# Rotary tables and temporaries in 16 instead of 32 bits, in an attention and mixture-of-experts layer

### What is the reference?

```python
def rope(x, freq):
    xf = x.astype(jnp.float32)
    x1 = xf[..., 0::2]
    x2 = xf[..., 1::2]
    cos = jnp.cos(freq)[None, :, None, :]
    sin = jnp.sin(freq)[None, :, None, :]
    r1 = x1 * cos - x2 * sin
    r2 = x1 * sin + x2 * cos
    out = jnp.stack([r1, r2], axis=-1).reshape(x.shape)
    return out.astype(x.dtype)
...
xn = _layernorm(x, axis=-1)
s = _L0_attn_ref(xn, qw, kw, vw, ow)     # Q, K, V; rope(Q), rope(K); causal softmax; @ ow
g = _silu(_L0_ffn_ref(xn, Wg, We, be))   # top 2 of 8 experts, softmax of their two gates
x = x + s * g
```

### What does the change do?

Both tables are made, stored and loaded in float16. The products of the rotation (four on VectorE, two buffers used twice on GpSimd) are held in float16, so that all twelve operations of a tile read and write float16. Order, engines, waits and the number of instructions stay as they are.

```diff
-    cos_h = nc.dram_tensor("c_cos", [S, 512], F32, kind="ExternalInput").ap()
-    sin_h = nc.dram_tensor("c_sin", [S, 512], F32, kind="ExternalInput").ap()
+    cos_h = nc.dram_tensor("c_cos", [S, 512], F16, kind="ExternalInput").ap()
+    sin_h = nc.dram_tensor("c_sin", [S, 512], F16, kind="ExternalInput").ap()
...
-        cosb = [c32(AR2, 49152, 1024), c32(AR2, 53248, 1024)]
+        cosb = [c16(AR2, 49152, 1024), c16(AR2, 51200, 1024)]
...
-        rt = [c32(AR2, 78336 + 2048 * i, 512) for i in range(4)]
-        pt = [c32(AR2, 86528 + 2048 * i, 512) for i in range(2)]
+        rt = [c16(AR2, 78336 + 1024 * i, 512) for i in range(4)]
+        pt = [c16(AR2, 86528 + 1024 * i, 512) for i in range(2)]
...
-    cos = np.tile(np.cos(fr), (1, NH)).astype(np.float32)
-    sin = np.tile(np.sin(fr), (1, NH)).astype(np.float32)
+    cos = np.tile(np.cos(fr), (1, NH)).astype(np.float16)
+    sin = np.tile(np.sin(fr), (1, NH)).astype(np.float16)
```

### Where does the old version spend its time?

One profiled execution on the slowest core, in us unless ns is written; L12 is line 12 of the kernel. 1 busy time (PEld: TensorE's weight loads), 2 busy tenths in 40 slices (PEclk: granted clock), 3 DMA queues, 4 the chain that ended last, 5 costly groups with the idle time before them and its releaser, 6 DMA issues.

```text
span 3451.1 us, 30266 instructions; the slowest of 8 cores (3412.8 to 3451.1 us)
## 1 busy us (share of the span) xinstructions
PE 2242.7 (65%) x9976; PEld 835.8 (24%) x9976; DVE 1044.2 (30%) x1529; ACT 965.3 (28%) x1373; POOL 537.5 (16%) x575
## 2 busy tenths in 40 slices
PE   2343443434357399699789789727777771777777
PEld 1111111111124144244334334301112120111212
DVE  2323323333334344234234334303212120321212
ACT  2111111212121200200100100024575751457585
POOL 1323223232334000000000000012111111211110
PEclk9665666766677599899899889957788885778888
DMA  3113544333111353363264154072021007202100
GB/s 102 55 37 69 87 70 80 61 67 74 55 47 56 57 90 49 67 102 52 53 105 63 44 100 77 29 167 61 1 62 49 1 15 158 61 1 61 49 0 25
DMA packets 380486, 212.34 MB, mean 62 GB/s; under 512 B 342944, under 2 KB 342944, under 8 KB 379824
## 3 DMA queue, kind: packets, MB, share of 16 engines
q1 hardware_dynamic: 365552, 142.76, 20.3%
q0 software_dynamic: 14784, 67.66, 8.5%
HBM read 92.67 MB, written 67.37 MB: 46 GB/s over the span
## 4 chain that ended last, share of the span: by engine, by line
PE 52%; POOL 11%; ACT 11%; issue 7%; SPq 6%; DMA 6%; DVE 5%; POOLq 0%; DVEq 0%; ACTq 0%
PE PA L657 13%; PE PB L657 13%; ACT AR L841 7%; SPq L237 6%; PE PV L760 5%; PE PA L413 5%; POOL AR L852 4%; PE PA L886 4%; PE PC L413 4%; DMA AR<-x_c 4%; PE PB L413 3%; PE PA L831 2%; PE PB L831 2%; ACT AR L770 1%; POOL AR L473 1%
## 5 line engine op out<-in xcount | busy, mean ns | idle before, releaser
L657 PE MATMUL PA<-AR 128*128 128x512 f16 x2048 | 472.6, 385 | 18.8 <-DMA AR<-we 18.8
L657 PE MATMUL PB<-AR 128*128 128x512 f16 x2048 | 462.9, 379 | 0.0
L760 PE MATMUL PV<-AR 128*128 128x512 f16 (+6 forms) x1280 | 417.4, 417 | 67.5 <-POOL AR L852 67.2
L356 PE MATMUL PV<-idn,AR 128*128 128x128 f16 x256 | 49.7, 254 | 603.3 <-DVE AR L367 581.0
L841 ACT ACTIVATE AR<-PA 128x1024 f16<-128x1024 f32 x320 | 303.3, 948 | 250.6 <-PE PA L831 248.2
L831 PE MATMUL PA<-AR 64*128 64x512 f16 x640 | 148.3, 455 | 295.8 <-ACT AR L841 144.1
L667 DVE SCALAR_TENSOR_TENSOR AR<-PA,wm,AR 128x512 f32<-128x512 f32 x256 | 192.1, 750 | 414.2 <-PE PA L657 222.3
L841 ACT ACTIVATE AR<-PB 128x1024 f16<-128x1024 f32 (+1 forms) x320 | 276.6, 864 | 90.5 <-PE PB L831 88.5
L852 POOL TENSOR_TENSOR AR<-AR,tri 128x256 f16<-128x256 f16 x256 | 170.7, 667 | 819.5 <-ACT AR L841 795.7
L657 PEld LDWEIGHTS PA<-AR 128*128 128x128 f16 x2048 | 202.7, 99 | 268.6 <-issue 33.3
L667 DVE SCALAR_TENSOR_TENSOR AR<-PB,wm,AR 128x512 f32<-128x512 f32 x256 | 192.1, 750 | 249.3 <-PE PB L657 230.8
(11 more groups left out here) (99 smaller groups left out, 2136.8 us busy)
## 6 DMA issues: line engine op xcount, KB each, us to landing
we<-we POOLq DMA_DIRECT2D x8, 2048.0 KB, 23.9
out_c<-AR SPq DMA_DIRECT2D x8, 2048.0 KB, 9.0
v_sp<-AR POOLq DMA_DIRECT2D x32, 264.0 KB, 4.7
AR<-v_sp POOLq DMA_DIRECT2D x2, 4224.0 KB, 25.7
AR<-x_c POOLq DMA_DIRECT2D x32, 256.0 KB, 5.4
AR<-c_cos SPq DMA_DIRECT2D x32, 256.0 KB, 3.3
AR<-c_sin SPq DMA_DIRECT2D x32, 256.0 KB, 4.5
q_sp<-AR SPq DMA_DIRECT2D x32, 256.0 KB, 2.5
```

The costliest lines, as they stand in the source:

```text
L356: W("tensor", lambda e, q=q, c=c, bp=bp: e.transpose(tp16[bp][:, :], xcn16[q][:, c * 128:(c + 1) * 128], idn[:, :]), waits=[("eV", tok[("x ...
L657: sl=slots[ib], half=half: e.matmul(PG[:, 512 * ib:512 * ib + 512], lhs, sl[:, c * D + half * 512: c * D + (half + 1) * 512], start=(c == ...
L760: nkc=nkc, p2=p2, mw=mw: e.matmul(PV2[0:mw, 512 * p2 + w0:512 * p2 + 512], v_sb[:, kc * VF + h * VW:kc * VF + h * VW + mw], expb3[sbk][:, ...
```

### What were the times without the change?

| | |
|---|---|
| time, median of 3 (lowest to highest) | 3473.27 us (3451.63 to 3624.8) |
| profiled execution | 3452.62 us, span 3451.1 us |
| spans of the 8 cores | 3412.8 to 3451.1 us |
| busy share of the span | PE 65%, DVE 30%, ACT 28%, POOL 16% |
| 0 to 600 us: busy PE, DVE, ACT, POOL | 221.84, 191.13, 114.03, 169.44 us |
| 600 to 1150 us: busy PE, DVE, ACT, POOL | 261.40, 196.89, 100.25, 182.75 us |
| granted TensorE clock: 0 to 1150, 1250 to 2310, 2310 to 3451 us | 0.70, 0.90, 0.79 of full |
| cosine, sine tile, 256 KB each: issue to landing | 3.3, 4.5 us |
| x tile, 256 KB: issue to landing | 5.4 us (median) |

### What was predicted before the run?

No engine is full in the first stage; a ring through GpSimd's rotation and the x load sets its pace. 25 turns x 1.8 us (1.3 GpSimd, 0.5 transfers) = 45 us off some 3455 us: 3410 us, within 3370 to 3460.

### What happened to the run time?

The kernel now needs 2.3% less time.

The changed kernel takes 3374.07 us (median), the kernel before 3460.12 us in the same series. The ratio is 0.9772, with a 95% interval of 0.9726 to 0.9817: 0.0228 x 3460 = 79 us less. Of every kernel here some executions take longer, with half of the cores at a lower granted clock, and the ratios leave these out while the medians count them, which is why the medians lie 86 us apart. The median of their spans went from 3434.2 to 3342.7 us.

The account below looks back on a forecast made before the run.

Parts of the forecast that it names:

- The likeliest case named: Whole kernel: the time changes by no more than 2% either way; chance 0.66.
- the sum: First stage: 25 turns x 1.8 us = 45 us off some 3455 us; later stages untouched.
- the ring: First stage: x load behind GpSimd's K rotation, then reduction, projections, evictions, next rotation; 36.83 us a turn, 25 turns.
- What counts is GpSimd: First stage, K rotation: six narrower GpSimd operations take about 8.0 instead of 9.3 us busy, 1.3 us less a turn.
- the comparison of about 1.6 us: GpSimd: 512 elements with 32-bit operands, about 1.6 us, set against the mask's all-16-bit multiply, 667 ns for 256.
- the 1.33 us derived from it: GpSimd's K rotation: at most 1.33 us for 512 16-bit elements, from the mask's 667 ns for 256.
- A faster VectorE crowds GpSimd off: First-stage rotations: faster VectorE crowds GpSimd off shared memory, ring keeps 36.8 us; 3455 us stays; no separate chance given.
- VectorE's gain is off the path, and the last tiles don't pay: First stage: VectorE ends before GpSimd and waits for the transfer; only 25 of 32 tiles pay the ring.
- The tables' transfers: First stage: halved and started earlier, they get out of the x transfer's way; estimated 0.5 us a turn.

### Why was the prediction right, and where its reasons were wrong?

The prediction said 3410 us within 3370 to 3460, by 45 us of gain. 3374.07 us were measured, 79 us of gain (ratio 0.9772): the direction and the range held, the latter by 4 us, and the gain was about three quarters larger than said. The likeliest case named, a change within 2% (0.66), is neither met nor excluded by a gain of 2.3% whose interval goes from 1.8 to 2.7%. Most of the sum's size rests on a term that was right by luck, as shown below.

**The main cause.** VectorE's operations of the Q rotation became 16-bit throughout, and an undisturbed one of 512 elements fell from 692 to 425 ns. VectorE and GpSimd run their rotations side by side and take turns, operation by operation, so the waiting that is part of GpSimd's operations became shorter by the same 0.27 us (four of the six fell by 0.26 to 0.27 us; the subtraction fell by 0.09 us and the addition, which now has nothing beside it, by 0.37 us). GpSimd's rotation lies in the ring that sets the pace of the first stage, in which each tile's rotation waits for a chain that starts behind the rotation before it. The number that shows it: with VectorE's products alone put back to 32 bits most of the gain is gone (ratio 0.9956, interval 0.9929 to 0.9982), and with GpSimd's products alone put back nearly all of it stays (0.9789, interval 0.9759 to 0.9819). And in the kernel before, all 32-bit, with the two rotations put one behind the other, GpSimd's six operations took 7.57 instead of 9.70 us.

**The ring was read rightly.** The x load stands on GpSimd's queue behind the rotation of K, and the sum over x, the transposes, the projection and the next rotation wait behind it, 25 times. One turn of this ring, from one tile's rotation on GpSimd to the next one's, fell from 34.8 to 31.8 us on the mean. The proof that GpSimd's end counts in them: in the kernel before, all 32-bit, with VectorE's rotation held back until GpSimd's had ended, VectorE ended 3.2 us later than before, GpSimd 2.1 us earlier, and the time fell by 1.1% (ratio 0.9893, interval 0.9848 to 0.9939).

**"What counts is GpSimd", by 1.3 us a turn for its narrower operands: the size was nearly right, the reason false.** GpSimd's six operations fell from 9.70 to 8.17 us, 1.5 us. But undisturbed, GpSimd's multiplication of two 16-bit tensors takes 1.15 us whether it writes 16 or 32 bits, and its subtraction 1.15 us from 16-bit and 1.26 us from 32-bit inputs. Its own width is worth 0.23 us of the 1.5; 1.3 us came from VectorE: with GpSimd's products alone back in 32 bits its six operations took 8.39 us, and with VectorE's alone back 9.46 us. The step that failed was the comparison of about 1.6 us, measured beside a working VectorE, with 667 ns for 256 elements, measured in attention, where VectorE is at rest most of the time. That the 1.33 us derived from it is close to the 1.33 to 1.40 us of three of the changed kernel's four multiplications is luck: undisturbed they take 1.15 us, and the rest is waiting for VectorE. The prediction saw the same effect on VectorE (692 ns alone, 1650 ns beside GpSimd) and didn't ask what it does to the other side. The Trainium skill, page "SBUF — State Buffer", section "SBUF: two separate sides", says that a VectorE operation with two inputs in SBUF and a GpSimd operation that reads SBUF exclude each other for the whole instruction. The traces agree but for some 0.14 us of each operation: the ends alternate, with 1.01 us for GpSimd and 0.55 us for VectorE before, 1.01 and 0.28 us after, where the operations alone take 1.15, 0.69 and 0.43 us.

**"A faster VectorE crowds GpSimd off" was the way to no gain that was named: the reverse happened.** A shorter VectorE operation holds GpSimd up for a shorter time.

**"VectorE's gain is off the path, and the last tiles don't pay": false.** In the last six turns no x is waited for, and VectorE's rotation comes ahead of its copies of the next tile's transposes. The chain of waits of the kernel before, core 7, in these turns:

```profile
1044.78 1.57 DVE AR L452
1046.35 1.56 DVE AR L454
1047.91 1.68 DVE AR L456
1049.95 1.12 issue
1051.07 1.64 DVE AR L462
```

and that of the changed kernel:

```profile
931.50 1.29 DVE AR L452
932.79 1.29 DVE AR L454
...
934.79 0.84 issue
935.63 1.37 DVE AR L462
```

This stretch is 7.93 us before (1044.78 to 1052.71) and 5.50 us after. The six turns fell from 22.9 to 20.5 us on the mean, 14.7 us in all, which the sum had left out. With the rotations one behind the other, where VectorE ends 3.2 us later, they were 26.3 us long.

**The tables' transfers: 0.5 us a turn was said for the way that they clear for x; the time from the issue of x's load to the sum over x fell by 1.0 us (4.78 to 3.77 us), but that isn't one effect.** The halved tables alone changed nothing (ratio 0.999). With the tables' loads put back to 256 KB in the changed kernel the ratio was 0.9814 against 0.9772, with intervals that overlap, and this time was 3.83 us on the cores whose granted clock was 0.80. Between the kernel before and the one with only narrow tables, whose times are the same, it differs by 0.76 us (4.78 and 4.02), so such a difference between two traces is not to be trusted to a few tenths. Against the one with only narrow tables the changed kernel has 25 x 1.51 = 38 us from GpSimd's rotation, 6 us from x, 13 us from the rest of the turn and 18 us from the last six turns: 75 us, and the two ratios are 0.022 apart, which is 75 us too.

**The rest of a turn, 0.5 us shorter: not in the sum.** It is TensorE's. From the first to the last matmul of a tile's projections it takes 12.93 us in the kernel before, 12.97 us with narrow tables alone and 12.45 us in the changed kernel (means of the 25 turns, cores 4 to 7), at a granted clock of 0.69, 0.69 and 0.71. The chain of waits of core 7 shows how, in pieces of two matmuls each, first before:

```profile
571.43 0.85 PE PA L413 x2
...
575.27 0.82 PE PA L413 x2
...
576.30 0.45 PE PA L413 x2
```

and in the changed kernel:

```profile
570.25 0.85 PE PA L413 x2
...
572.78 0.45 PE PA L413 x2
```

A pair takes 0.85 us at 1.2 GHz and 0.45 us at 2.4 GHz, and in the changed kernel the clock rises earlier in the tile. TensorE does no projection for 21.9 us ahead of a tile's before and for 19.3 us after. The stretch goes with the length of the turn in all eight kernels, 12.8 to 13.0 us where a turn takes 33.8 us or more and 12.4 to 12.6 us where it takes less, but no run changes the one without the other, so that the shorter pause is the cause is not shown.

VectorE's own speed has a rule in the Trainium skill, page "VectorE: DVE Perf Modes", section "What auto-detection actually checks": `tensor_tensor` goes at twice the rate if every tensor of it is 16-bit, with steps of one element. The traces agree: with narrow tables alone, 16-bit inputs and a 32-bit output, its first multiplication still takes 692 ns, and 425 ns when the output is 16-bit too. That is why narrow tables alone gained nothing.

### What carries over to other kernels?

Where VectorE and GpSimd work side by side on SBUF, compare the ends of their operations: if they alternate, each engine's duration holds the other's operation, and the cheapest way to speed up the one on the path can be to shorten the other's operations, or to move them behind it. Look then at what starts when the moved ones end: here it was the tables' loads, which then left behind a copy of weights and came late on some cores. To cost an operation, take its duration from a stretch in which the other engine rests. And follow a pipeline to its last iterations: another engine can set the pace there than in the middle.

### What was not expected of the hardware?

- Beside VectorE's operations of 0.69 us three of GpSimd's four multiplications, 1.15 us alone, took 1.60 to 1.66 us and the fourth 1.42 us; beside those of 0.43 us it was 1.33 to 1.40 us and 1.15 us. VectorE's took up to 1.71 us.
- GpSimd's product of two 16-bit tensors of 128x512 takes 1.15 us whether it is written in 16 or in 32 bits (1148 to 1162 ns); its subtraction and addition took 1.26 us from 32-bit inputs and 1.15 us from 16-bit ones.
- With nothing narrower than before, running the two engines' six operations one behind the other took 11.8 us for both instead of 9.7 us side by side, so the overlap saved 2.1 us of 11.8, and made the one on the path 2.1 us longer (9.70 against 7.57 us).
